# Idle TensorE products in the first attention and the first layer, and on a zero tile at the start

## What was changed

`keep_warm` may now take another tile than the identity. The tile `zeros` grows from one row to 128 and is cleared as GpSimd's first work instead of after its constants. TensorE multiplies it by itself eight times before it waits for the first input. Further idle products, with a fixed count at each place, go ahead of waits in the first attention, after it, ahead of the first feed-forward part, and ahead of the second attention's first transposes, first queries and scores. Nothing that is computed changes.

```diff
-        zeros = sb("zeros", [1, D])
+        zeros = sb("zeros", [P, D])
...
-                sp.dma_start(token_rows[k][0:1, :], zeros[:, :]).then_inc(sem("zeroed"), 16)
+                sp.dma_start(token_rows[k][0:1, :], zeros[0:1, :]).then_inc(sem("zeroed"), 16)
...
         def _(pool):
+            pool.memset(zeros[:, :], 0.0).then_inc(sem("zeros"), 1)
...
-            pool.memset(zeros[:, :], 0.0).then_inc(sem("zeros"), 1)
             norm(0)
...
-            def keep_warm(n, spare):
+            def keep_warm(n, spare, idle=ident):
 
                 for _ in range(n):
-                    mm(bank[spare][:, 0:P], ident, ident)
+                    mm(bank[spare][:, 0:P], idle, idle)
...
             def prep0():
+                pe.wait_ge(sem("zeros"), 1)
+                keep_warm(8, 7, zeros[:, :])
                 pe.wait_ge(sem("a_in"), 16)
...
+                keep_warm(1, 7)
                 pe.wait_ge(sem("cT"), 1)
...
             def att0():
                 pe.wait_ge(sem("prep0"), 4)
                 for b in range(B):
+                    keep_warm(2 - 2 * b, 7)
                     pe.wait_ge(sem("yT"), b + 1)
                     mm(bank[5 + b][:, :], wqc[:, :], yT[:, b, :]).then_inc(sem("q0_ps"), 1)
                 for b in range(B):
+                    keep_warm(2, 7)
                     pe.wait_ge(sem("q0"), b + 1)
...
                 context1()
-                for b in range(B):
+                keep_warm(5, 3)
+                for b in range(B):
+                    if b:
+                        keep_warm(2, 1)
                     pe.wait_ge(sem("pn0"), b + 1)
...
                 for b in range(B):
+                    if b == 0:
+                        keep_warm(2, 1)
                     pe.wait_ge(sem("oq0"), b + 1)
...
                 context2()
+                keep_warm(10, 3)
...
                 def queries(b):
-                    if k == 1 and b == 0:
+                    if b == 0:
                         keep_warm(3, 4)
...
+                if k == 0:
+                    keep_warm(18, 4)
                 norm_T(l, (0,))
                 queries(0)
-                if k == 1:
-                    keep_warm(3, 4)
+                keep_warm(3, 4)
                 pe.wait_ge(sem("kblk"), 4 if k == 0 else 6)
...
             prep0()
+            keep_warm(4, 7)
             norm_T(0)
             att0()
             norm_T(1)
+            keep_warm(2, 2)
             ffn0()
```

## The program it belongs to

```python
x = x + tanh(g_xattn[0]) * L0_xattn(layernorm(x), ctx)      # one head of 128; q = (x hW^T + hb) qW^T + qb, and so on
x = x + tanh(g_ffn[0])   * L0_ffn(layernorm(x))             # 128 -> 512 -> 128, rounded to small float formats
x = x + tanh(g_xattn[1]) * L1_xattn(layernorm(x), ctx, ctx) # 16 heads of 8, features exp(z) and exp(-z)
x = x + tanh(g_ffn[1])   * L1_moe(layernorm(x))             # 8 experts of 512, the best two
...                                                         # L2_xattn, L2_moe (8 experts of 352, the best one), L3_xattn, L3_ffn
```

## Where the time went without the edit

| what | value |
|---|---|
| median of 3 runs | 394.62 us (393.81 to 396.89) |
| the profiled execution's own time | 391.95 us |
| its span | 390.1 us |
| TensorE busy in the span | 323.3 us (83%) |
| VectorE busy in the span | 237.9 us (61%) |
| mean granted TensorE clock | 0.894 |
| idle time of TensorE before the input has landed | 4.24 us |
| idle time of TensorE before the transposes at 27.68 us | 2.80 us, ended by VectorE's y |

### One profiled run, no edit

One profiled execution on the slowest core, in us unless ns is written; L12 is line 12 of the kernel. 1 busy time (PEld: TensorE's weight loads), 2 busy tenths in 40 slices (PEclk: granted clock), 3 DMA queues, 4 the chain that ended last, 5 costly groups with the idle time before them and its releaser, 6 DMA issues.

```text
span 390.1 us, 7290 instructions
## 1 busy us (share of the span) xinstructions
PE 323.3 (83%) x2531; PEld 260.5 (67%) x2531; DVE 237.9 (61%) x736; ACT 150.9 (39%) x343; POOL 158.1 (41%) x183
## 2 busy tenths in 40 slices
PE   4969489997786999999999899789799989982633
PEld 3544336876685899999995477669576679961213
DVE  4573756997576155553357999764233234679876
ACT  3514227877312223232411687712054430330361
POOL 3349331333302477767314233340537752434002
PEclk9997959999998899999999999758699999997556
DMA  7990000000121777777240000000021212000001
GB/s 264 428 386 2 0 0 2 1 3 3 44 66 54 243 226 233 232 239 222 96 124 2 0 2 2 2 29 29 27 24 53 54 37 69 0 2 1 0 0 54
DMA packets 17991, 31.69 MB, mean 81 GB/s; under 512 B 2402, under 2 KB 9572, under 8 KB 17316
## 3 DMA queue, kind: packets, MB, share of 16 engines
q1 hardware_dynamic: 15524, 26.24, 19.9%
q0 software_dynamic: 2432, 4.99, 4.9%
HBM read 26.63 MB, written 4.59 MB: 80 GB/s over the span
## 4 chain that ended last, share of the span: by engine, by line
PE 48%; DVE 29%; issue 10%; POOL 5%; DMA 4%; ACT 4%; DVEq 0%; POOLq 0%; ACTq 0%; SPq 0%
PE bank L501 41%; DVE arena L1283 6%; DVE mx L1392 5%; PE bank L524 3%; POOL result_rows L449 2%; DVE stats L1289 2%; POOL arena L434 2%; DMA arena<-token_rows,row_from 2%; DVE y L1306 2%; PE bank L695 1%; DVE hmx L1759 1%; DVE x L1413 1%; PE bank L824 1%; ACT arena L1116 1%; DMA pack_a_sb<-pack_a 1%
## 5 line engine op out<-in xcount | busy, mean ns | idle before, releaser
L501 PE MATMUL bank<-pack_a_sb 128*128 128x128 f32 x420 | 57.0, 294 | 7.5 <-DMA pack_a_sb<-pack_a 4.2
L501 PEld LDWEIGHTS bank<-pack_a_sb 128*128 128x128 f32 x420 | 54.1, 208 | 8.2 <-DMA pack_a_sb<-pack_a 4.2
L1283 DVE TENSOR_TENSOR arena<-arena,bank 128x512 f32<-128x512 f32 (+1 forms) x38 | 23.6, 620 | 55.8 <-PE bank L501 54.9
L434 POOL DMA_INDIRECT arena<-token_rows,row_from x38 | 37.1, 977 | 40.5 <-DVE row_from L1527 29.5
L413 POOL TENSOR_TENSOR arena<-arena 128x512 f16<-128x512 f32 (+1 forms) x32 | 28.6, 916 | 60.3 <-ACT arena L1131 60.3
L449 POOL DMA_INDIRECT result_rows<-arena,row_to x38 | 37.6, 990 | 33.8 <-DVE arena L1555 28.4
L501 PE MATMUL bank<-kblk,arena 128*128 128x385 f32 (+3 forms) x112 | 40.0, 494 | 1.4 <-ACT arena L1100 0.9
L1182 ACT ACTIVATE arena<-bank 128x512 f32<-128x512 f32 (+1 forms) x38 | 20.7, 545 | 47.9 <-PE bank L501 47.9
L501 PE MATMUL bank<-d_sb,arena 128*128 (+1 forms) x274 | 37.2, 276 | 1.8 <-DVE arena L1555 1.8
L1033 ACT ACTIVATE yT<-bank 128x512 f32<-128x512 f32 x16 | 9.6, 598 | 67.8 <-PE bank L524 67.8
L501 PEld LDWEIGHTS bank<-d_sb,arena 128*128 128x128 f32 (+1 forms) x274 | 33.6, 192 | 2.7 <-issue 2.7
(11 more groups left out here) (267 smaller groups left out, 602.0 us busy)
## 6 DMA issues: line engine op xcount, KB each, us to landing
g_ring<-gate SPq DMA_DIRECT2D x23, 256.0 KB
u_ring<-up SPq DMA_DIRECT2D x23, 256.0 KB
d_sb<-down SPq DMA_DIRECT2D x1, 2048.0 KB, 14.5
d_sb<-down SPq DMA_DIRECT2D x1, 1536.0 KB, 23.0
token_rows<-y SPq DMA_DIRECT2D x6, 256.0 KB, 2.2
g_sb<-gate SPq DMA_DIRECT2D x1, 1408.0 KB, 17.1
u_sb<-up SPq DMA_DIRECT2D x1, 1408.0 KB, 19.8
pack_d_sb<-pack_d SPq DMA_DIRECT2D x1, 1175.0 KB, 9.2
```

What stands on the lines that cost most here:

```text
L434: pool.indirect_dma_start(xsl[:, s % XR, :], None, token_rows[k], row_of(row_from, s))\
L501: return pe.matmul(o, lhsT=l, rhs=r, start=start, stop=stop, skip_group_check=True)
L1283: return dve.tensor_tensor(o, a, b, op)
```

## Timing with the edit

The edit saved 1.3% of the run time.

The kernel after took 389.68 us (388.99 to 390.75, 4 runs), against 394.79 us for the kernel before in the same session (393.81 to 396.89): a ratio of 0.9866 with a 95% interval of 0.9819 to 0.9913, or 5.1 us less. In a later session it was 388.28 us against 393.29 us, ratio 0.9871 (0.9805 to 0.9937). The forecast was 388.7 us. Some executions of a kernel are slower as a whole; a ratio here compares the others alone, and need not be the quotient of the medians beside it.

What follows compares the result with a forecast made beforehand. The prediction took TensorE to bound the first layer, with products slowed by a lower clock after idle stretches. Gains of 4.3 + 1.3 + 0.3 = 5.9 us from 394.6 gave 388.7 us, range 386.5 to 392.5 us.

Steps and rivals of the forecast that it cites:

- The entry: Second attention's entry: 18 idle products keep the clock, giving back 1.8 us in queries, 2.1 scores, 0.4 transposes: 4.3 us.
- The first feed-forward part: Layer one's feed-forward: ten idle products fill a 2.80 us gap; 1.8 us back less 0.5 us for two before ready work.
- The first attention: First attention: zero products mend half-speed queries, some 2 us; about seven idle products before ready operands cost 0.26 us each; net 0.3.
- The way to the other side: Short waits between idle products let the clock fall anyway; 17 before ready operands cost 4.4 us: 399 us; chance of slower 0.06.

## Review

### Why the prediction was right in its sum and wrong in two of its terms

By the stages of the traces the main cause of the gain is the second attention's entry, where idle products, which nobody reads, now fill TensorE's wait for the normed input y. From the first normed y to the first exponentials it took 15.01 and 14.85 us in two traces of the kernel before and 11.05 us in both traces of the kernel after, 3.9 us less, of a measured gain of 5.1 us (394.79 to 389.68 us). With these idle products alone the kernel took 386.84 us against 393.08 us, and in another session 386.57 us against 392.97 us.

1. **The entry, forecast at 4.3 us: right, 3.9 us.** The forecast took 1.8 us from the queries, 2.1 us from the scores and 0.4 us from the transposes. Measured in the first traces: 3.78 to 1.98 us, 4.33 to 2.32 us, and for the transposes only 1.15 to 1.00 us, 0.15 us. The 18 idle products took 4.24 us, 0.24 us each where 0.26 us was taken, and left 0.88 us of the gap idle; the granted clock stayed at 1.00. In all five traces with the 18 this stage took 11.05 or 11.06 us. With 6 in their place, 3.55 us stayed idle, the clock fell, and the stage took 12.38 us; yet that kernel was no slower as a whole (386.64 us against 393.29 us), so part of its gain lies behind this stage (item 4). At this place filling the gap does decide whether the clock holds. The price of a fall depends on when the clock comes back: 12.38 to 15.01 us for this stage in the traces in which it fell.

2. **The first feed-forward part, forecast at 1.3 us: not to be relied on.** The step that failed is that filling one gap of 2.80 us holds the clock. Behind the ten idle products TensorE still waited three times for the normed input and its copy (0.62, 0.69 and 0.27 us in the first trace of the kernel after, around transposes that themselves wait), and the clock fell there: the two idle products next took 1.06 us, and the first product 1.68 us. From the first sum to the next y that stage took 23.75 and 23.84 us in the traces of the kernel after, against 24.07 and 23.75 us before. In one execution of the kernel with the first layer's idle products alone the clock did not fall; the first product then took 1.02 us and the stage 22.56 us, which is the forecast gain. With the same ten and two idle products it fell in four traces and held in that one, behind a wait of 0.62 us ahead of the transposes in the one that held and of 0.61 or 0.62 us in three of those that fell. In the fourth, without the idle products inside the first attention, it fell with no wait listed there.

3. **The first attention, forecast at 0.3 us gained: it lost 1.6 to 2.2 us in the traces of the kernel after** (18.36 and 18.37 us from the second statistics to the first sum, against 16.75 and 16.20 us in the kernel before; against 16.20 to 17.49 us in all five traces without idle products there, 0.9 to 2.2 us). The forecast was that the products on the zero tile would mend the slow queries, for some 2 us, and that about seven idle products in front of ready operands would cost most of that (1.8 us at 0.26 us each). The first half failed. The zero products did bring TensorE up to speed: the products behind them took 0.53 and 0.60 us, where they had taken 0.88 and 1.06 us. But in the first trace of the kernel after TensorE then waited 1.50 us for y and 0.69 us more between the transposes, and the clock fell behind these waits, at about 12.4 us. The two query products took 3.26 us there and 3.47 us in the second trace (3.32 and 2.82 us before). They ran fast (1.88 and 1.98 us) in two of the five traces with the zero products, those whose first wait for y was shortest (0.63 and 0.53 us, against 0.76, 0.79 and 1.50 us); five traces do not make this a rule. What stayed was the price that the forecast did name, and at about its size. Two idle products stand in 0.96 us ahead of the queries. Five stand in 1.28 us ahead of the first transposes of the probabilities, which VectorE had ready at 21.07 us and which TensorE began at 21.93 us. Where the clock held and the idle products stood, the stage took 16.68 us: no loss and no gain.

4. **What made up for it was not in the forecast.** From the second statistics to the exponentials the traces of the kernel after are 1.5 to 2.7 us shorter (53.2 and 53.3 us, against 55.8 and 54.8 us), not 5.1. From there to the end no line was changed, yet this rest took 324.0 and 326.8 us in the two traces of the kernel after and 327.7 and 327.6 us in the two of the kernel before; in all six traces with idle products at the entry it was 324.0 to 326.8 us, in the four without 326.9 to 328.4 us. The time that TensorE spent there at half clock, added up from the granted clock of 1 us stretches, is 51 to 58 us in the six and 58 to 65 us in the four. One of the places is the end of the second attention: behind a wait of 2.28 us in the first trace of the kernel before, ten instructions took 2.34 us at a clock of 0.50, and behind 2.29 us in the first trace of the kernel after they took 1.25 us at 1.00. There the clock fell in all four traces without idle products at the entry and in three of the six with them. Why it falls for less time once the entry is shorter is open.

5. **The way to the other side,** that the clock falls all the same and 17 idle products in front of ready operands cost 4.4 us, came true in part: the clock fell in both first-layer stages of both traces of the kernel after. The loss, 1.6 to 2.2 us in the first attention, was smaller than the entry's gain.

So the sum came out (5.9 us forecast, 5.1 us measured) with one term right, two too high, and an unforeseen one (0.8 to 3.7 us in the traces, behind the exponentials) of about the size that they lacked. That the total came this close is in part luck.

The parts do not add up. The first layer's idle products alone took 390.93 and 388.70 us against 393.08 and 392.97 us; the entry's alone 386.84 and 386.57 us; both together 389.68 us in one session and 388.28 us in another. The intervals of the last two kinds overlap, so it is not shown that the first layer's part costs time beside the entry's, only that it adds none that could be measured. Nor do the times show that the entry's part adds to the first layer's: without it the ratio to the kernel before was 0.9873 and 0.9876, with it 0.9866 and 0.9871. So the entry's share rests on the stages, and on its gain when alone. Why the first layer's part gains when alone is settled only in part: one of its two traces keeps the clock through the first layer, and one does not. Nor was the earlier clearing of the zero tile ever taken out by itself; every changed kernel has it.

TensorE's clock before its first recorded fall is told by durations alone. The clock line reads 1.00 from the start, while the first attention's query products took 1.66 us each in the kernel before, against 0.99 us for the same form later, and the zero tile's products 0.47 us each in the kernel after, against 0.24 us for idle products later. The Trainium skill, "TensorE: Matmul & The Clock Gate", section "What's actually happening", says that the slow state is the default and that activity releases it, at 1.2 and 2.4 GHz. The durations agree with that and not with the line.

The same idle products held the clock in one execution and not in others. The same section of the Trainium skill says that the point at which the clock comes up varies from run to run, since what watches TensorE's activity does not restart with the kernel. The traces show a variation of this kind, in the falls too; that this is its reason, no run here shows.

### What to carry to other kernels

Idle products pay where one long wait stands ahead of a block of dense products: here 18 of 0.24 us in a gap of 4.9 us gave 3.9 us. Before a chain of short waits the outcome changes from one execution to the next: ahead of the first feed-forward part they held the clock in one trace of five. Those that stand in front of operands that are ready delay them, so count them against the wait as it will be after the change. Compare stages from a common event in two traces or more of each kernel: here the landing of one input moved the same kernel's first stages by 2.8 us. And time each part of a change alone: here each of the two gained by itself, and together they gained no more than the entry's part alone.

### What was not expected of the hardware

- The second half of x reached VectorE at 6.53 us in one execution of the kernel before and at 9.32 us in another, with the transfers issued at the same times up to 3.2 us. From its issue to its landing it took 4.8 and 7.6 us.
- The granted clock came back after falls of different length at one and the same stage: with no idle products at the second attention's entry the scores took 4.33, 4.17, 3.95 or 2.31 us.
- Behind equal waits of 2.28 and 2.29 us at the end of the second attention the clock fell in one execution and held in another: ten instructions took 2.34 us and 1.25 us.
- Fewer idle products (6 for 18) let the clock fall, and the kernel was no slower by its time (386.64 us, against 386.84 and 386.57 us).
